# Normalisers of a linear-attention layer as quarters of the array, with a reordered first tile and tail

### Which function is being tuned?

```python
# x is one sequence, layernorms in between
q = heads(x @ Wq + bq); k = heads(x @ Wk + bk); v = heads(x @ Wv + bv)
qp = relu(q @ rw) + EPS                  # 16 heads, 64 features each
kp = relu(k @ rw) + EPS
kv = kp^T v
norm = qp . sum_s(kp)                    # one number per token and head
out = (qp @ kv) / (norm + EPS)
x = x + layernorm(out @ Wo + bo)

h = layernorm(x); hp = h shifted by one token
xr = mu_r*h + (1-mu_r)*hp;  xk = mu_k*h + (1-mu_k)*hp
x = x + layernorm(sigmoid(xr @ W_r) * (square(relu(xk @ W_k)) @ W_v))
```

### What was edited?

For tiles 1 to 15, the normaliser matmuls of a pair of chunks become four matmuls of 64x64 with 512 columns, one on each quarter of TensorE's array, and write four half-banks; the pairs are issued in two groups of two, behind the first and the fifth key chunk, in banks 2, 3, 6 and 7. The key chunks take other banks. ScalarE takes the logarithm of each quarter by itself (64 partitions, 512 elements), swapping halves where the quarter lies on the other half, with a bias table `cX` rearranged to match, and one exponential of 128x1024 for the pair; VectorE multiplies a pair at once. Tile 0 keeps its whole normalisers. In the first step VectorE does the last mixes (`xr_of`) ahead of the last two evictions. Phase A's first store of `rstd` is issued in step 3 and the others in steps 6, 9 and 13. In the tail the third sub-tile's gating is ahead of the first outputs, its statistics are closed by themselves, and the last output is computed and stored in two halves.

```diff
--- before.py
+++ after.py
-        rcp = f32(RKA).rearrange("p (n t) -> p n t", n=2)
+        rcp = [f32(R).rearrange("p (n t) -> p n t", n=2) for R in (RKA, RKB)]
...
+        def rslot(i, c):
+
+            return rcp[c // 2 % 2 if i > 0 else 0][:, c % 2, :]
+
+        def n_end(i):
+
+            return 8 + 16 * i
+
+        def p_end(i, p):
+
+            return 8 + 4 * (i - 1) + p + 1
+
+        def n_bank(p, y):
+
+            return bank((2, 6)[p % 2] + y)
+
+        def k_bank(i, c):
+
+            if i == NT - 1:
+                return bank(4 + c % 4)
+            return bank((4, 5, 0, 1, 4, 5, 4, 5)[c])
...
-                elif c == 1:
+                elif c < 2:
                     pe.wait_ge(sem["kr"], 8 * (i - 1))
                 else:
-                    pe.wait_ge(sem["nl"], 8 * i - 1 + c // 2)
+                    pe.wait_ge(sem["nl"], n_end(i - 1))
                 q_chunk(i, c, 4 + c % 3)
...
                 if i + 1 < NT:
                     if c < 2:
-                        pe.wait_ge(sem["qr"], 8 * (i + 1) + 6 + 2 * c)
+                        pe.wait_ge(sem["qr"], 8 * (i + 1) + 7 + c)
+                    elif c < 4:
+                        if i == 0:
+                            pe.wait_ge(sem["ye"], 3)
+                        else:
+                            pe.wait_ge(sem["fe"], 4 * (i - 1) + 3)
                     else:
-                        pe.wait_ge(sem["nl"], 8 * (i + 1) + c - 1)
-                elif c >= 3:
-                    pe.wait_ge(sem["kr"], 8 * i + c - 2)
+                        pe.wait_ge(sem["kr"], 8 * i + (1, 2, 5, 6)[c - 4])
+                elif c >= 4:
+                    pe.wait_ge(sem["kr"], 8 * i + c - 3)
+                elif c >= 2:
+                    pe.wait_ge(sem["nl"], n_end(i))
                 else:
-                    pe.wait_ge(sem["nl"], 8 * (i + 1))
                     pe.wait_ge(sem["kr"], 8 * i)
-                b = 4 + (2 * c + 2) % 3
+                p = k_bank(i, c)
...
-            def n_b(i, c):
-
-                if c == 0:
-                    pe.wait_ge(sem["qr"], 8 * i + 7)
+            def n_b(i, g):
+
+                pe.wait_ge(sem["qr"], 8 * i + (6 if g == 0 else 8))
+                if g == 1:
+                    pe.wait_ge(sem["nl"], n_end(i - 1) + 8)
                 else:
-                    pe.wait_ge(sem["kr"], 8 * (i - 1) + c)
-                n_chunk(i, c, 4 + (2 * c + 3) % 3)
+                    pe.wait_ge(sem["nl"], n_end(i - 1))
+                    if i == 1:
+                        pe.wait_ge(sem["ye"], 4)
+                    else:
+                        pe.wait_ge(sem["fe"], 4 * (i - 1))
+                for p in (2 * g, 2 * g + 1):
+                    for y in range(2):
+                        rs = slice(64 * y, 64 * y + 64)
+                        for h in range(2):
+                            c = 2 * p + (h ^ y)
+                            ins = pe.matmul(
+                                n_bank(p, y)[64 * h:64 * h + 64, :],
+                                ksbd[rs, c, rs], qn[rs, c, :],
+                                start=True, stop=True)
+                    ins.then_inc(sem["pn"], 1)
 
             def r_b(i, s):
                 if s == 0:
                     pe.wait_ge(sem["xr"], 8 * (i + 1))
                     if i == 0:
                         pe.wait_ge(sem["wrl"], 64)
+                if s == 1 and i + 1 < NT:
+                    pe.wait_ge(sem["nl"], n_end(i + 1) - 4)
...
-                    if i + 1 < NT:
-                        n_b(i + 1, c)
+                    if i + 1 < NT and c in (0, 4):
+                        n_b(i + 1, c // 4)
...
+            def q_pair(i, p):
+                v.wait_ge(sem["rcp"], 8 * i + 2 * p + 2)
+                v.wait_ge(sem["pn"], p_end(i, p))
+                v.scalar_tensor_tensor(qn[:, 2 * p:2 * p + 2, :],
+                                       qn[:, 2 * p:2 * p + 2, :], EPS,
+                                       rcp[p % 2], OP.add, OP.mult
+                                       ).then_inc(sem["qn"], 2)
...
-                    if i == 0:
+                    if i == 0 and c < 6:
                         kr_of(i, c)
                     xr_of(i, c)
-                    if i == 0 and 0 < c < 5:
-                        q_norm(1, c - 1)
+                    if i == 0 and c == 3:
+                        q_pair(1, 0)
                 if i == 0:
-                    for c in range(4, NCH):
-                        q_norm(1, c)
+                    q_pair(1, 1)
+                    kr_of(i, 6)
+                    kr_of(i, 7)
+                    q_pair(1, 2)
+                    q_pair(1, 3)
                 v.wait_ge(sem["xk"], 8 * (i + 1))
                 v.wait_ge(sem["xr"], 8 * (i + 1))
                 v.tensor_copy(h2T[:, :, 15:16], h2T[:, :, 15 + TT:16 + TT]
@@ -1066,20 +1122,35 @@
                         kr_of(i, c)
                         if c > 0:
                             ks_of(i, c - 1)
-                            q_norm(i + 1, c - 1)
-                    q_norm(i + 1, 7)
+                        if c in (3, 5, 7):
+                            q_pair(i + 1, c // 2 - 1)
                     ks_of(i, 7)
+                    q_pair(i + 1, 3)
                 else:
                     for c in range(NCH):
                         ks_of(i, c)
                 if i > 0:
                     for s in range(NSUB):
                         out_of(i - 1, s)
-            for s in range(NSUB):
-                f_of(NT - 1, s)
-                if s % 2 == 1:
-                    out_of(NT - 1, s - 1)
-                    out_of(NT - 1, s)
+            def out_last(half):
+
+                n = NU - 1
+                sl = slice(512 * half, 512 * half + 512)
+                v.wait_ge(sem["rsf"], NU // 2 + 1)
+                v.scalar_tensor_tensor(YF[:, 1, sl], YF[:, 1, sl],
+                                       rsf[:, n:n + 1], xslot(n)[:, sl],
+                                       OP.mult, OP.add
+                                       ).then_inc(sem["os"], 1)
+
+            f_of(NT - 1, 0)
+            f_of(NT - 1, 1)
+            f_of(NT - 1, 2)
+            out_of(NT - 1, 0)
+            out_of(NT - 1, 1)
+            f_of(NT - 1, 3)
+            out_of(NT - 1, 2)
+            out_last(0)
+            out_last(1)
...
-                if s % 4 == 1:
-                    sl = slice(4 * s - 4, 4 * s + 12)
-                    sc.wait_ge(sem["rs"], s + 3)
+                if s in (3, 6, 9, 13):
+                    n = (3, 6, 9, 13).index(s)
+                    sl = slice(16 * n, 16 * n + 16)
+                    sc.wait_ge(sem["rs"], 4 * n + 4)
...
+            def n_bias():
+
+                for y in range(2):
+                    for h in range(2):
+                        k = h ^ y
+                        sc.activation(cX[64 * h:64 * h + 64, y:NCH:2],
+                                      cB[64 * y:64 * y + 64, k:NCH:2],
+                                      AF.Copy).then_inc(sem["cX"], 1)
+
+            def n_quad(i, p):
+
+                sc.wait_ge(sem["pn"], p_end(i, p))
+                if p == 0:
+                    sc.wait_ge(sem["dd"], 4 * i)
+                    if i == 1:
+                        sc.wait_ge(sem["cX"], 4)
+                sc.wait_ge(sem["qn"], 8 * i + max(2 * p - 2, 0))
+                for c in (2 * p, 2 * p + 1):
+                    for y in range(2):
+                        h = (c % 2) ^ y
+                        hs = slice(64 * h, 64 * h + 64)
+                        sc.activation(rslot(i, c)[64 * y:64 * y + 64, :],
+                                      n_bank(p, y)[hs, :], AF.Ln,
+                                      bias=cX[hs, 2 * p + y:2 * p + y + 1]
+                                      ).then_inc(sem["nl"], 1)
+                sc.wait_ge(sem["nl"], n_end(i - 1) + 4 * p + 4)
+                both = rcp[p % 2].rearrange("p n t -> p (n t)")
+                sc.activation(both, both, AF.Exp, scale=-1.0
+                              ).then_inc(sem["rcp"], 2)
...
+                    n_bias()
...
-                        n_out(i + 1, c, 4 + (2 * c + 3) % 3)
+                    for p in range(4):
+                        n_quad(i + 1, p)
...
+            def rstd_one(n):
+
+                sl = slice(n, n + 1)
+                k = NU // 2 + n - (NU - 2)
+                sc.wait_ge(sem["sqf"], n + 1)
+                sc.activation(rsf[:, sl], ssf[:, sl], AF.Ln,
+                              scale=1.0 / D, bias=lneps[:, 0:1]
+                              ).then_inc(sem["lnf"], 1)
+                sc.wait_ge(sem["lnf"], k)
+                sc.activation(rsf[:, sl], rsf[:, sl], AF.Exp,
+                              scale=-0.5).then_inc(sem["rsf"], 1)
+
+            sq_f(NT - 1, 0)
+            sq_f(NT - 1, 1)
+            rstd_f(NT - 1, 0)
+            sq_f(NT - 1, 2)
+            rstd_one(NU - 2)
+            sq_f(NT - 1, 3)
+            rstd_one(NU - 1)
...
```

(51 more changed lines are left out.)

### What did one profiled run look like?

The page is one execution under the profiler, slowest core; times in us unless marked ns, Lnnn a source line. Parts: engine busy times, 40 slices in busy tenths (PEclk is TensorE's granted clock), DMA queues, the critical chain, the costliest instruction groups (busy, mean ns, idle before and its releaser), DMA issues.

```text
span 1649.5 us, 25749 instructions; the slowest of 8 cores (1642.8 to 1649.5 us)
## 1 busy us (share of the span) xinstructions
PE 1601.2 (97%) x7676; PEld 743.3 (45%) x7676; DVE 1125.2 (68%) x1770; ACT 862.9 (52%) x1503; POOL 334.4 (20%) x286
## 2 busy tenths in 40 slices
PE   4999999999999999999999999999999999999996
PEld 2444444444444544444444444444444444444452
DVE  5867776777557675867657685675867657685683
ACT  3532222221106575766657575665766657575664
POOL 1534333333452202020120202202020120202000
PEclk9999999999999999999999999999999999999998
DMA  9896556655858424242342324414242342324212
GB/s 241 226 132 175 91 114 181 131 155 134 93 87 164 67 33 132 52 134 67 94 135 52 122 39 135 121 41 133 52 132 64 99 134 52 121 40 128 88 41 103
DMA packets 123384, 178.68 MB, mean 108 GB/s; under 512 B 81008, under 2 KB 81008, under 8 KB 123248
## 3 DMA queue, kind: packets, MB, share of 16 engines
q1 hardware_dynamic: 101280, 134.52, 27.6%
q0 software_dynamic: 13712, 42.47, 16.8%
q10 hardware_dynamic: 8256, 0.03, 0.3%
HBM read 168.58 MB, written 33.59 MB: 123 GB/s over the span
## 4 chain that ended last, share of the span: by engine, by line
PE 89%; DMA 4%; DVE 3%; ACT 2%; issue 2%; SPq 0%; DVEq 0%; ACTq 0%
PE PS L316 38%; PE PS L440 13%; PE PS L593 12%; PE PS L347 11%; PE PS L333 11%; DMA RX<-x 3%; PE PS L447 2%; PE PS L585 1%; DMA RST<-wkT 1%; DVE bst L679 1%; ACT junk L1253 0%; ACT junk L1239 0%; DVE RV L978 0%; PE PS L306 0%; DMA RT<-RKB 0%
## 5 line engine op out<-in xcount | busy, mean ns | idle before, releaser
L333 PE MATMUL PS<-RW,RT 128*128 128x512 bf16 x1024 | 242.5, 382 | 0.1
L316 PE MATMUL PS<-RST,RV 128*128 128x512 bf16 x1024 | 223.6, 379 | 1.6 <-DVE RV L987 1.6
L316 PE MATMUL PS<-RWC,RW 128*128 128x512 bf16 x1024 | 223.8, 379 | 0.9 <-DVE RYF L936 0.9
L905 DVE TENSOR_TENSOR RYF<-PS,boB 128x1024 f32<-128x1024 f32 x64 | 78.4, 1225 | 209.5 <-PE PS L316 207.7
L316 PE MATMUL PS<-RWO,RT 128*128 128x512 bf16 x1008 | 220.2, 379 | 0.0
L593 PE MATMUL PS<-RV,RST 128*128 128x512 bf16 x896 | 211.7, 379 | 0.0
L440 PE MATMUL PS<-RT,RWQ 128*128 128x512 bf16 x960 | 210.8, 379 | 0.9 <-DVE RV L748 0.9
L1385 POOL TENSOR_TENSOR RKA<-RKA,RYF 128x512 f32<-128x512 f32 x128 | 148.0, 1157 | 252.7 <-DVE RYF L733 250.6
L1400 POOL TENSOR_TENSOR RT<-RT,rB 128x1024 bf16<-128x1024 bf16 x60 | 126.3, 2130 | 304.2 <-DVE RYF L958 281.9
L316 PEld LDWEIGHTS PS<-RST,RV 128*128 128x128 bf16 x1024 | 100.1, 98 | 122.3 <-issue 2.0
L316 PEld LDWEIGHTS PS<-RWC,RW 128*128 128x128 bf16 x1024 | 100.1, 98 | 122.0 <-issue 1.4
(11 more groups left out here) (133 smaller groups left out, 2039.8 us busy)
## 6 DMA issues: line engine op xcount, KB each, us to landing
RX<-x SPq DMA_DIRECT2D x128, 512.0 KB, 8.3
out<-RYF SPq DMA_DIRECT2D x64, 512.0 KB, 6.4
RT<-xt POOLq DMA_DIRECT2D x62, 512.0 KB, 7.8
RST<-wkT SPq DMA_DIRECT2D x8, 512.0 KB, 17.4
rB<-rsd SPq DMA_DIRECT2D x16, 256.0 KB, 3.2
boB<-wo SPq DMA_DIRECT2D x5, 512.0 KB, 3.3
boB<-wqT SPq DMA_DIRECT2D x4, 512.0 KB, 7.1
RWO<-wqT SPq DMA_DIRECT2D x4, 512.0 KB, 18.1
```

The lines of the kernel that those rows point to most:

```text
L316: ins = pe.matmul(p[:, half * 512:(half + 1) * 512], lhs(kd), rhs(kd, half), start=(kd == 0), stop=(kd == NCH - 1))
L333: ins = pe.matmul(p, XT[j % 3][:, kd, i * 128:(i + 1) * 128], WP[:, kd, sl], start=(kd == 0), stop=(kd == NCH - 1))
L905: v.tensor_tensor(YF[:, s % 2, :], pair(s % 2), boB[:, :], OP.add).then_inc(sem["ye"], 1)
```

### What were the times without the change?

| | |
|---|---|
| median of 3 executions | 1651.03 us (1649.72 to 1657.46) |
| profiled execution, its own time | 1651.01 us |
| its span, slowest core | 1649.5 us (cores 1642.8 to 1649.5) |
| TensorE busy | 1601.2 us (97%) |
| VectorE busy | 1125.2 us (68%) |
| ScalarE busy | 862.9 us (52%) |
| GpSimd busy | 334.4 us (20%) |
| granted TensorE clock, mean | 0.995 to 0.997 of full speed |

### What happened to the run time?

Change in run time: -1.1%.

| | before | after |
|---|---|---|
| median | 1652.35 us (1649.72 to 1657.46, 4 runs) | 1634.13 us (1633.63 to 1634.23, 4 runs) |
| ratio | | 0.9885, 95% interval 0.986 to 0.9911 |
| span, fastest and slowest core | 1642.8, 1649.5 us | 1629.8, 1632.5 us |
| TensorE busy | 1601.2 us | 1595.2 us |
| VectorE, ScalarE busy | 1125.2, 862.9 us | 1119.2, 933.0 us |

The time fell by 18.2 us, 1.1%. A later pair of runs gave the ratio 0.9889 (0.9876 to 0.9902). In the profiled executions the scatter between the cores became smaller too: 6.7 us before, 2.7 after; in the later pair the new kernel's cores still lay 3.9 to 8.3 us apart. All medians and counts of cores in this document are over the executions in which no die ran at a lowered clock.

What follows compares the result with a forecast made beforehand. TensorE, busy 97% of the span, was taken to bound the kernel where the change acts. Quarters 7, first tile 1.6 and tail 4 us summed to 12.6 us, giving 1638.5 us, range 1631 to 1647.

Steps and rivals of the forecast that it cites:

- The moved store of rstd gives nothing: Phase A's store of rstd, issued in a later step: claimed to give nothing, no term in the sum.
- Quarters: 7 us forecast: Normalisers of fifteen tiles: four quarters together give back 13.0 us, weight loads and array mode changes keep part; 7 us taken.
- the rival of one after another: Normalisers: quarters run one after another, 51.8 us in place of 25.9, so 1671 us; slower was given 0.09.
- The other page named in the forecast: Trainium skill on four packed matmuls, 3.07 times one after another; by it the quarters' term would be 9.0 us.
- ScalarE's price: Logarithms and joint exponential: 4.0 us per pair against about 2.6; second group's wait near zero, both due at 1049.3.
- First tile: 1.6 us forecast: First tile: mixes move ahead of two evictions, which takes out the wait of 1.6 us.
- Tail: 4 us forecast: Kernel's end: third sub-tile's scaling and output leave the last chain, last output is stored by halves; 4 us.

### Why was the prediction nearly right, and what it left out?

The forecast was 1638.5 us, 12.6 us faster than 1651.03 us; the measurement is 1634.13 us, and 18.2 us faster than the 1652.35 us of the kernel before beside it. No single part is the cause. The largest is that the normalisers' matmuls run four at a time on the quarters of TensorE's array: with whole matmuls in the same places 6.05 us of it were lost again. The gain is made of four: 6.05 us from the quarters, 2.6 from the rest of the first tile, 4.3 from the tail, and about 5 on the slowest core from the moved store. The first three, 12.9 us, stand in stretches that hardly scatter; the last is read from times that scatter by some us. The step of the forecast that failed is the last one.

**"The moved store of rstd gives nothing" was wrong.** Phase A stores the row statistics `rstd` in four parts; the change issues the first in step 3 in place of step 1 and the second in step 6 in place of 5. With the stores alone moved, the old kernel went from 1655.9 to 1651.1 us (ratio 0.9966, 0.9953 to 0.9979). With the stores alone put back, the new one went from 1637.8 to 1644.8 us on the same chip, with one of four executions inside the range of the other's. An 8 KB store of `rstd` is 2064 small packets; issued at 82.8 us, in step 1, it fell among loads of x, which landed after 28.8 us (median) in place of 3.9. Behind the store in step 1, VectorE waited 2.0 us or more for such a load on all 24 profiled cores; with the store in step 3 none of 48 cores waited there. On core 7 of the kernel before, in its profile, a load of x made VectorE wait 7.26 us and TensorE 3.9, and the clock after the pause cost 1.7 us more. The forecast asked whether the line that issues the store waits or is waited for, and never what its packets do to the loads behind it. The sign was there: TensorE's waits of the kernel before hold one of 3.9 us, far longer than any other in the middle of phase A, and phase A took from 453.4 to 459.3 us over the cores. Where a stretch has the same work on each core and does not take the same time, something outside the instructions sets it; here it was a load behind a store.

The store's effect is mostly on the slowest core, and the slowest core is the time. The median core gained about 1.5 us, the slowest 4.8 in the old kernel and 7.0 in the new one. Of the cores, 41 of 80 ended more than 3.5 us behind the fastest in the old kernel and 7 of 32 with its stores moved; 16 of 32 in the new kernel with the stores put back and 8 of 32 without. On another chip, too, fewer cores were late with the stores moved (40 of 184 against 73 of 152), but their slowest core stood as far above the median core (4.4 to 9.2 us, and 5.3 with the stores put back), so the 4.8 to 7.0 us are shown on one chip only.

What scatter is left has a place. In step 3 the store is nearly harmless: behind it, 3 of 48 cores waited, 0.4 to 1.1 us. The third and the fourth store, in steps 9 and 13 of every kernel here, are followed after 16 to 20 us by waits of TensorE for a load of activations, 0.3 to 3.9 us, on 26 of the 72 profiled cores, whether the first two were moved or not. These two were never moved by themselves, so what they cost in time is not shown. Why step 3 forgives more was not tried; nor was a store in fewer packets.

**Quarters: 7 us forecast, 6.05 measured.** The mechanism was right. With whole 128x128 normalisers in the same places and banks the steps took 6.05 us more. Issuing each set of four quarters twice added 12.94 us for 60 sets, 0.216 us a set, the time of one whole matmul: four run at once, and the rival of one after another (1671 us) is out. So 60 pairs do save 13.0 us. A group of eight pays 0.65 us and not 0.43: in the timeline there is a gap of 0.09 us in front of it and one of 0.13 behind it, and with whole matmuls in its place there is neither. That is 0.22 us per group, 0.23 by the stretches, and in 30 groups it gives back 6.9 of the 13.0 us; the forecast had put this at 6.0. The Trainium skill (TensorEngine Tiling (Array Packing), Key Properties) says that changing the tiling mode drains TensorE; the trace agrees, with these gaps at both changes. The other page named in the forecast (TensorE: Matmul & The Clock Gate, Measured speedup vs the span model) gives 3.07 for four packed row tiles; four quarters here, two by rows and two by columns, took the time of one matmul, a factor of four, and the loss was in the change of mode, once per group. The measurement decides.

**ScalarE's price: no wait, as forecast, by 0.2 us.** The forecast let the second pair's logarithms end just when the second group of quarters wants their banks. Four logarithms took 2.81 us and the joint exponential 1.06 (forecast 2.8 and 1.3). ScalarE is busy 70 us longer in sum and none of it shows, since the second pair's logarithms end at 1040.16, 0.16 us before the chunk that the next quarters stand behind. The load of the sigmoid's table, forecast to keep its place, began 3.1 us after the gate product's start in place of 1.7, and the first sigmoid 4.4 us after it in place of 3.8; TensorE, with another pair of banks to fill, did not wait.

**First tile: 1.6 us forecast, 2.56 measured.** The key chunks of the first tile went from 18.26 to 15.30 us; 0.40 of that is the quarters', by the kernel with whole normalisers. The wait of 1.6 us for the mixes is gone, as forecast. So is one of 0.6 us for an eviction, which the forecast did not count though it stood among the waits. From start to start the two had held TensorE up by 1.76 and 0.80 us, 2.56 together, which is all of it. This order was not undone by itself.

**Tail: 4 us forecast, 4.3 measured.** The stretch from TensorE's last matmul to the end went from 13.8 to 9.5 us, and with the order of gating and outputs, the joint statistics and the whole last output of the old tail put back it was 13.8 to 14.1 again.

So without the store the parts give 12.9 us against the 12.6 forecast. That they agree so well is luck in part: the quarters gave 1 us less than forecast and the first tile and the tail 1.3 more. The store explains the rest, 5.3 us, within its scatter.

### What carries over to other kernels?

A block-diagonal matmul on a full array does half its work on zeros; as quarters, four at a time, it cost half here, but each visit to the quartered array cost 0.22 us beside, so put as many quarters in one visit as the banks allow. A small strided store is not small for the DMA queues: count its packets, place it where no load is due behind it, and when one such store has been moved look behind the others. On eight cores look at the scatter of each stretch over the cores, not at the slowest core alone; what differs there with the same work is a load or the granted clock, and the time takes the worst of it.

### What did the runs show of the hardware?

- A store of 8 KB as 2064 small packets, alone on its queue, took 24.3 us to land among other loads; the other three of the same kernel took 20.1 us or more, and the four of the kernel after 18.5 to 20.1. While the first passed, all queues together moved 37 GB/s. The Trainium skill (DMA: Bandwidth & Descriptors, Specifications) asks for transfers of at least 512 B for line rate; the trace agrees, with 2083 of 2259 packets under that.
- After TensorE had stood for 3.88 us, its granted clock was 0.57 in the next 4 us, as this table by stretch of the kernel before shows (us, PE, PEld, DVE, ACT, POOL busy, PEclk, DMA share, GB/s); much of that time was at the lower of the two levels, 1.2 GHz:

```profile
117.00:122.00 5.00, 1.12 (x11) 0.54 (x10) 4.79 (x11) 3.41 (x4) 2.31 (x2) 1.00 0.87 256
122.00:126.00 4.00, 4.00 (x16) 1.59 (x14) 3.71 (x9) 3.34 (x4) 1.76 (x2) 0.57 0.80 219
```

- The stretch from the first query product to the first key chunk took either about 51.2 or about 52.9 us, in every kernel here. In the kernel after, core 7 had 53.0: behind a wait of 1.6 us the granted clock was 0.72 over 6 us. The same wait on core 7 of the kernel before lies in a stretch at the full clock (1.00 over 5 us). The same pause, then, costs 1.7 us in one case and nothing in another; the runs do not say why.
- A logarithm on 64 partitions by 512 elements took 0.684 us (median), as long as one on 128 partitions (0.687).
